# Input products of a state-space scan: turned on TensorE with the factor B as a diagonal matrix, instead of scaled first and then turned

## The chip, the core and the metric

One core of a Trainium2 chip runs the whole program. The metric is the device time of one execution in microseconds (us); lower is better. The engines are named PE (TensorE; PEld is its weight load), DVE (VectorE), ACT (ScalarE), POOL (GpSimd) and SP (SyncE, which here only issues transfers).

## What is computed

Four residual layers on x of shape 2 x 1024 x 128: a selective state-space layer, a product with the signs of a 128 x 128 weight, a gated scan layer, and the sign product again, each on normalised x. The change lies in the first of them:

```python
xr = x @ in_proj_w + in_proj_b
x_in, res = (xr[..., :D_INNER], xr[..., D_INNER:])
...
xc = jax.nn.silu(xc)
proj = xc @ x_proj_w + x_proj_b
d_raw, Bm, Cm = jnp.split(proj, 3, axis=-1)
delta = jax.nn.softplus(d_raw @ dt_proj_w + dt_proj_b)
A = -jnp.exp(A_log)
dA = jnp.exp(delta[..., None] * A)
dBx = (delta * xc)[..., None] * Bm[:, :, None, :]
def step(h, inp):
    dA_t, dBx_t, c_t = inp
    h = dA_t * h + dBx_t
    y = jnp.einsum('bdn,bn->bd', h, c_t)
    return (h, y)
```

There are 256 channels d, 16 states n and 1024 tokens for each of the two sequences. The input product dBx is u = delta * xc, one value for each token and channel, times B, one value for each token and state.

## The kernel before

**Tiling.** The tokens of both sequences are cut into four chunks of 512 (CT), and each chunk makes 16 steps, one for each state n; 64 steps in all (STEPS). The 256 channels are two halves h of 128 partitions, with the tokens of the chunk along the free axis. A step does, for each half: dA = exp(delta * A) by ACT (L713); the input product; the scan along the tokens by DVE (L973), which writes the states hst. Then POOL multiplies the states by C (L528, both halves in one instruction of 128x1024; two steps of the last chunk are left to DVE, L981), and PE turns the eight 128x128 blocks of the result and adds them into two banks yT, so that the sum over n is made in PSUM (L1178), LAG = 4 steps later.

**The input product.** With the tokens along the free axis B would have to be spread over all partitions. One step of each chunk (n = 0, DIRECT) does that: a transfer spreads B (brep), POOL multiplies (L508, bxd), and the scan reads SBUF. The other 15 steps, 60 in all, go a second way. At the start of a chunk u is turned once (L1090 on PE, copied out by ACT in L644), so that uT has tokens on the partitions, in TJ = 4 tiles of 128 tokens x 256 channels; there B is one value per partition (bT). In each step the four tiles are scaled by it into bxT: by ACT in four instructions of 128x256 (L703), or for n = 4, 8 and 12 (BY_POOL) by POOL in one instruction of 128x1024 (L518), three steps ahead (AHEAD). PE then turns the eight blocks back, four into each of two banks of bx (L1165, which calls `turn`, L1003), and the scan of DVE reads these banks. There are N_BXT = 4 buffers of bxT and N_BX = 3 banks of bx: a bank is written again when the scan three halves before has read it.

**The order of the work.** Every engine walks the same list of half steps (`in_order`, L350). Beside the steps it places the tasks of two other stages at half steps that the tables S1 and S2 name: stage 1 prepares the next chunk (normalisation, the projection with convolution taps L1047, B and C L1067, delta L1081, softplus, u), and stage 2 takes the chunk before through the other three layers (its gate products are L1104, its row products L1016 and L1022; `xs`, L893, is the scaled input of the gated layer, made after a chain of small POOL instructions). So PE, DVE, ACT and POOL each run in a fixed order, and each waits on semaphores for the others. bxT[0] serves once more near the end, as the place of a turned x (`turned_x3`).

**What of this the change touches:** L229 (bxT), L512 to L520 (POOL's scaled copy), L641 to L646 (uT), L694 to L705 (ACT's scaled copies), L1157 to L1165 (PE's turns).

Of the kernel before, what the change touches and what calls it, by code (L numbers as in the profile page):

```python
# [7 lines left out]
DI, NS, KC = 256, 16, 4  # L8
# [59 lines left out]
def turned_before(s):  # L68

    return s - direct_before(s)  # L70
# [90 lines left out]
def build(nc, x, in_w, in_b, conv_w, conv_b, xp_w, xp_b, dt_w, dt_b, a_log, d_skip, op_w, op_b,  # L161
# [6 lines left out]
    with ctx:  # L168
        def sb(name, shape):
            return ctx.enter_context(nc.sbuf_tensor(name, shape, fp32))  # L170
# [4 lines left out]
        def sem(name):  # L175
            return ctx.enter_context(nc.semaphore(name))
# [49 lines left out]

        cwb = crep[:, 0, 0:KC * DI // CT, :].rearrange("p a (k d) -> p (a k) d", d=DI)
        brep = sb("brep", [128, N_BREP, CT])
        bxT = sb("bxT", [128, N_BXT, TJ, DI])  # L229
        bxd = sb("bxd", [128, N_BXD, H, CT])  # L230
        dA = sb("dA", [128, N_DA, H, CT])
        hst = sb("hst", [128, N_H, H, CT + TAIL * (NS // N_H)])
# [20 lines left out]
        def bank_plan():  # L253
# [42 lines left out]

        crep_in = [sem(f"crep_in{q}") for q in range(N_CREP)]
        brep_in = [sem(f"brep_in{q}") for q in range(N_BREP)]
        bxT_done, bxT_pool, bx_ready, bxd_done, dA_done, scan_done, hc_done, hcv_done, red_done = (
            sem(n) for n in "bxT_done bxT_pool bx_ready bxd_done dA_done scan_done hc_done hcv_done red_done".split())  # L300

        (s_yev, s_yp, s_yd, s_yg, s_opp, s_x1, s_x1p, s_x1T, s_f1, s_x2, s_nrm, s_nrme, s_inrm, s_sxs, s_xs,
         s_base, s_xsp, s_xsT, s_kz, s_kc, s_wop, s_x3, s_x3p, s_x3T, s_f2, s_x4, s_out) = (
# [41 lines left out]
        def turned_x3(c):  # L345


            return bxT[:, 0].rearrange("p j d -> p (j d)")[:, 0:CT] if c == NCH - 2 else xT[:, :]

        def in_order(stage1, stage2, step):  # L350

# [66 lines left out]
        def _(pool):  # L418
# [79 lines left out]
            def step(s, half):  # L498
                a = s + AHEAD
                if half == 0 and 0 <= a < STEPS and direct(a):  # L500
                    ca, k = a // NS, direct_before(a)
                    pool.wait_ge(brep_in[k % N_BREP], 16 * (k // N_BREP + 1))
                    if k >= N_BXD:
                        pool.wait_ge(scan_done, 2 * direct_step(k - N_BXD) + 2)

                    for t0, t1 in FIRST_PARTS if a == 0 else [(0, CT)]:
                        pool.wait_ge(s_u, s1_through(ca) - (t1 < CT))
                        last = nc.gpsimd.tensor_tensor(bxd[:, k % N_BXD, :, t0:t1], u[:, :, t0:t1],  # L508
                                                       brep[:, k % N_BREP, t0:t1].unsqueeze(1).broadcast_to([128, H, t1 - t0]),
                                                       ALU.mult)  # L510
                    last.then_inc(bxd_done, 1)
                if half == 0 and 0 <= a < STEPS and by_pool(a):  # L512
                    ca, par, t = a // NS, a // NS % 2, turned_before(a)
                    pool.wait_ge(s_uT, 2 * (ca + 1))
                    pool.wait_ge(s_bT, s1_through(ca))
                    if t >= N_BXT:
                        pool.wait_ge(bx_ready, 2 * (t - N_BXT) + 2)
                    nc.gpsimd.tensor_tensor(bxT[:, t % N_BXT], uT[:, par],  # L518
                                            bT[:, par, :, a % NS:a % NS + 1].broadcast_to([128, TJ, DI]),
                                            ALU.mult).then_inc(bxT_pool, 1)  # L520
                if half == 1 and 0 <= s < STEPS and not by_vector(s):
                    c, n = s // NS, s % NS
                    pool.wait_ge(scan_done, 2 * s + 2)
                    q = s // PER_CREP
                    pool.wait_ge(crep_in[q % N_CREP], 16 * (q // N_CREP + 1))
                    if s >= N_HC:
                        pool.wait_ge(red_done, s - N_HC + 1)
                    nc.gpsimd.tensor_tensor(hC[:, s % N_HC], states(s),  # L528
                                            crep[:, q % N_CREP, s % PER_CREP, :].unsqueeze(1).broadcast_to([128, H, CT]),
                                            ALU.mult).then_inc(hc_done, 1)  # L530
# [4 lines left out]
        def _(act):  # L535
# [18 lines left out]
            def stage1(p, now):  # L554
# [60 lines left out]
                if "bT" in now:  # L615
                    act.wait_ge(s_bTp, p + 1)
                    if c >= 2:
                        act.wait_ge(bxT_pool, len(BY_POOL) * (c - 1))
                    columns = tiles(plan["1", p, "bTp"][:, 0:(j1 - j0) * 3 * NS], 3 * NS)
                    nc.scalar.activation(bT[:, par, j0:j1], columns[:, :, NS:2 * NS], ACT.Copy).then_inc(s_bT, 1)  # L620
                for h in range(H):
# [19 lines left out]
                for q in range(j0 // 2, j1 // 2):  # L641
                    if f"uT{q}" in now:
                        act.wait_ge(s_uTp, 2 * c + q + 1)
                        nc.scalar.activation(uT[:, par, 2 * q:2 * q + 2, :],  # L644
                                             plan["1", p, f"uTp{q}"][:, :].rearrange("p (j d) -> p j d", j=2),
                                             ACT.Copy).then_inc(s_uT, 1)  # L646
# [45 lines left out]
            def step(s, half):  # L692
                if not 0 <= s < STEPS:
                    return  # L694
                c, n, par = s // NS, s % NS, s // NS % 2
                if half == 0 and not direct(s) and not by_pool(s):
                    t = turned_before(s)
                    act.wait_ge(s_uT, 2 * (c + 1))
                    act.wait_ge(s_bT, s1_through(c))
                    if t >= N_BXT:  # L700
                        act.wait_ge(bx_ready, 2 * (t - N_BXT) + 2)
                    for j in range(TJ):
                        last = nc.scalar.activation(bxT[:, t % N_BXT, j, :], uT[:, par, j, :], ACT.Copy,  # L703
                                                    scale=bT[:, par, j, n:n + 1])
                    last.then_inc(bxT_done, 1)  # L705
                if half == 1:
                    if n == 0:
                        act.wait_ge(s_delta, s1_through(c))
                        act.wait_ge(s_aneg, 1)
                    if s >= N_DA:  # L710
                        act.wait_ge(scan_done, 2 * (s - N_DA) + 2)
                    for h in range(H):
                        nc.scalar.activation(dA[:, s % N_DA, h, :], delta[:, par, h, :], ACT.Exp,  # L713
                                             scale=aneg[:, h, n:n + 1]).then_inc(dA_done, 1)
# [273 lines left out]
        def _(pe):  # L988
# [167 lines left out]
            def step(s, half):  # L1156
                if half == 0 and 0 <= s < STEPS and not direct(s):  # L1157
                    t = turned_before(s)
                    if by_pool(s):
                        pe.wait_ge(bxT_pool, by_pool_before(s) + 1)  # L1160
                    else:
                        pe.wait_ge(bxT_done, t - by_pool_before(s) + 1)
                    for h in range(H):
                        bank = claim(bx[(2 * t + h) % N_BX], (scan_done, 2 * s + h + 1))
                        turn(bank, bxT[:, t % N_BXT, :, h * 128:(h + 1) * 128], bx_ready)  # L1165
                r = s - LAG
                if half == 1 and 0 <= r < STEPS:

# [40 lines left out]
```

## Time and profile before

| | |
|---|---|
| time, median of 3 runs | 387.64 us (386.41 to 388.16) |
| profiled execution | 388.39 us, span 386.7 us |
| mean granted clock of PE | 0.872 of full speed |
| PE busy | 286.9 us (74%), 1640 matmuls |
| DVE busy | 325.0 us (84%) |
| ACT busy | 245.4 us (63%) |
| POOL busy | 253.7 us (66%) |
| transfers | 22.30 MB, mean 58 GB/s |

The span runs from the first instruction to the last; the time of the execution also holds what lies around it, 1.7 us here. The profile names an operation by its line, what it writes and what it reads. Matmuls are pipelined: the duration of one (about 0.27 us for 128 columns) is longer than the distance to the next, so the cost of a run of matmuls is read from where the run starts and where the next begins. A granted clock of 1.00 is 2.4 GHz, 0.50 is 1.2 GHz, and a value between is a mean over a stretch that holds both.

### The profile page before, as it was taken

The page shows a single profiled execution, that of the slowest core. Times are in us where ns is not written, and L with a number is a line of the kernel's source. Part 1 is how long each engine was busy: PE and PEld are TensorE (multiplying, and loading weights), DVE is VectorE, ACT ScalarE, POOL GpSimd, SP SyncE. Part 2 cuts the span into 40 slices and gives each one's busy share as a digit, 9 for nine tenths or more (in the row PEclk, how much of TensorE's full clock was granted, in tenths as well). Part 3 has the DMA queues.
Part 4 walks back from the last instruction along what each step waited for, and adds up shares of the span by engine and source line. Part 5 has one row for each costly group of instructions (what it writes and reads, how often), then busy time and mean ns, then how long its engine had stood idle before and what let it go on. Part 6 is the DMA issues. An engine that isn't in the chain of part 4 may idle for free.

```text
span 386.7 us, 5087 instructions
## 1 busy us (share of the span) xinstructions
PE 286.9 (74%) x1640; PEld 223.5 (58%) x1640; DVE 325.0 (84%) x454; ACT 245.4 (63%) x477; POOL 253.7 (66%) x169
## 2 busy tenths in 40 slices
PE   6993989374997894186987994187576964989795
PEld 5752566364765673175656763075356953867574
DVE  3559788589969988988998989888999999999456
ACT  1287899991779699083877599177754890732060
POOL 2506888697886588927855689936755988421811
PEclk9896899978898996588998999578988996899979
DMA  7215011402030121020202003020202041000000
GB/s 209 86 46 209 0 65 45 142 1 110 1 108 39 72 93 51 0 108 3 108 0 81 31 21 123 0 109 2 108 2 105 5 117 48 0 2 2 2 27 27
DMA packets 9485, 22.30 MB, mean 58 GB/s; under 512 B 1322, under 2 KB 6420, under 8 KB 7412
## 3 DMA queue, kind: packets, MB, share of 16 engines
q1 hardware_dynamic: 9172, 21.20, 15.6%
q10 hardware_dynamic: 288, 0.79, 0.6%
q8 instruction: 13, 0.21, 0.2%
q14 instruction: 12, 0.10, 0.1%
HBM read 20.68 MB, written 1.31 MB: 57 GB/s over the span
## 4 chain that ended last, share of the span: by engine, by line
PE 35%; DVE 26%; issue 11%; ACT 7%; POOL 6%; DVEq 0%; POOLq 0%; ACTq 0%
DVE hst L973 10%; PE yT L1178 9%; PE bx L1003 8%; DVE xs L893 6%; PE side L1104 5%; PE side L1047 4%; ACT bxT L703 2%; PE side L1016 2%; ACT dA L713 2%; POOL rstd L442 2%; PE side L1003 1%; DVE xln L790 1%; DVE delta L843 1%; POOL hC L528 1%; POOL nrm L453 1%
## 5 line engine op out<-in xcount | busy, mean ns | idle before, releaser
L528 POOL TENSOR_TENSOR hC<-hst,crep 128x1024 f32<-128x1024 f32 x62 | 154.4, 2500 | 61.2 <-DVE hst L973 51.6
L1003 PE MATMUL bx<-ident,bxT 128*128 128x128 f32 x480 | 77.2, 305 | 33.5 <-DVE hst L973 22.9
L1003 PEld LDWEIGHTS bx<-ident,bxT 128*128 128x128 f32 x480 | 62.1, 157 | 56.3 <-DVE hst L973 23.3
L713 ACT ACTIVATE dA<-delta,aneg 128x512 f32<-128x512 f32 x128 | 84.3, 711 | 3.1 <-DVE delta L843 3.1
L703 ACT ACTIVATE bxT<-uT,bT 128x256 f32<-128x256 f32 x192 | 81.3, 497 | 0.1
L973 DVE TENSOR_TENSOR_SCAN hst<-dA,hst,bx 128x512 f32<-128x512 f32 x60 | 72.7, 1258 | 9.1 <-PE bx L1003 9.1
L973 DVE TENSOR_TENSOR_SCAN hst<-dA,bx 128x512 f32<-128x512 f32 x60 | 69.3, 1199 | 10.8 <-PE bx L1003 9.8
L1178 PE MATMUL yT<-ident,hC 128*128 128x128 f32 x512 | 77.0, 302 | 0.0
L1178 PEld LDWEIGHTS yT<-ident,hC 128*128 128x128 f32 x512 | 68.7, 159 | 5.7 <-issue 5.7
L893 DVE TENSOR_SCALAR xs<-xt,mv,sxs 128x128 f32<-128x128 f32 x16 | 27.5, 1774 | 9.7 <-POOL sxs L455 9.7
L653 ACT ACTIVATE xT<-side 128x512 f32<-128x512 f32 (+1 forms) x10 | 5.5, 548 | 47.0 <-PE side L1003 47.0
L1104 PE MATMUL side<-xT,wkg 128*128 128x512 f32 (+1 forms) x62 | 30.2, 592 | 0.0
L1047 PE MATMUL side<-xlnT,wtap 128*128 128x512 f32 (+1 forms) x64 | 28.4, 583 | 0.0
L518 POOL TENSOR_TENSOR bxT<-uT,bT 128x1024 f32<-128x1024 f32 x12 | 28.1, 2340 | 0.0
L439 POOL TENSOR_SCALAR ve<-mv 128x4 f32<-128x4 f32 (+1 forms) x19 | 4.3, 224 | 34.7 <-DVE mv L777 34.3
L1003 PE MATMUL side<-ident,xs 128*128 128x128 f32 x14 | 5.8, 436 | 27.9 <-DVE xs L893 27.9
L442 POOL TENSOR_TENSOR rstd<-ve,powers 128x4 f32<-128x4 f32 (+2 forms) x19 | 20.3, 1066 | 1.6
L1003 PEld LDWEIGHTS side<-ident,xs 128*128 128x128 f32 x14 | 2.4, 172 | 31.4 <-DVE xs L893 17.8
L508 POOL TENSOR_TENSOR bxd<-u,brep 128x1024 f32<-128x1024 f32 (+1 forms) x5 | 9.9, 1983 | 13.9 <-DVE u L848 13.9
L774 DVE BATCH_NORM_STATS2 st<-xt 128x6 f32<-128x128 f32 x64 | 14.2, 280 | 5.3 <-DMA xt<-in_L_attn_a_x_dram 4.8
L1047 PEld LDWEIGHTS side<-xlnT,wtap 128*128 128x128 f32 x64 | 12.6, 209 | 9.3 <-issue 8.5
L471 POOL TENSOR_TENSOR delta<-scc,delta 128x1024 f32<-128x1024 f32 (+1 forms) x4 | 8.7, 2178 | 12.8 <-DVE delta L826 12.8
(168 smaller groups left out, 454.9 us busy)
## 6 DMA issues: line engine op xcount, KB each, us to landing
crep<-bc_scr SPq DMA_DIRECT2D x16, 1024.0 KB, 4.7
xt<-in_L_attn_a_x_dram SPq DMA_DIRECT2D x4, 256.0 KB, 4.0
brep<-bc_scr SPq DMA_DIRECT2D x4, 256.0 KB, 3.0
out_dram<-xt SPq DMA_DIRECT2D x3, 256.0 KB, 6.4
crep<-in_L_attn_a_conv_w_dram ACTq DMA_DIRECT2D x1, 512.0 KB
wkg<-in_L_attn_b_W_ugg_dram SPq DMA_DIRECT2D x1, 384.0 KB, 4.3
win<-_L_attn_a_in_proj_w_dram ACTq DMA_DIRECT2D x1, 256.0 KB, 3.2
out_dram<-xt SPq DMA_DIRECT2D x2, 128.0 KB, 1.8
```

The lines of the kernel that those rows point to most:

```text
L442: nc.gpsimd.tensor_tensor(rstd[i][:, 0:n, j0:j1], ve[i][:, 0:n, j0:j1], powers[:, 0:n, j0:j1], ALU.pow).then_inc(s_rstd[norm_place(i)], 1)
L518: nc.gpsimd.tensor_tensor(bxT[:, t % N_BXT], uT[:, par], bT[:, par, :, a % NS:a % NS + 1].broadcast_to([128, TJ, DI]), ALU.mult).then_inc( ...
L528: nc.gpsimd.tensor_tensor(hC[:, s % N_HC], states(s), crep[:, q % N_CREP, s % PER_CREP, :].unsqueeze(1).broadcast_to([128, H, CT]), ALU.mu ...
L703: last = nc.scalar.activation(bxT[:, t % N_BXT, j, :], uT[:, par, j, :], ACT.Copy, scale=bT[:, par, j, n:n + 1])
L713: nc.scalar.activation(dA[:, s % N_DA, h, :], delta[:, par, h, :], ACT.Exp, scale=aneg[:, h, n:n + 1]).then_inc(dA_done, 1)
L774: nc.vector.bn_stats(st[i][:, j, :], src[:, j, :]).then_inc(s_bst[norm_place(i)], 1)
L893: nc.vector.tensor_scalar(xs[:, j, :], xt[:, c, j, :], mv[NORM2][:, j, 0:1], sxs[:, j:j + 1], ALU.subtract, ALU.mult).then_inc(s_xs, 1)
L973: nc.vector.tensor_tensor_scan(out=states(s)[:, h, :], data0=dA[:, s % N_DA, h, :], data1=src, initial=0.0 if first else kept(s, h), op0=A ...
L1003: last = nc.tensor.transpose(bank[:, j * 128:(j + 1) * 128], src[:, j, :], ident[:, :])
L1047: last = nc.tensor.matmul(bank[:, 0:n], wtap[:, t, h * 128:(h + 1) * 128], xlnT[:, t0 + t:t1 + t], start=(t == 0), stop=(t == KC - 1))
L1104: nc.tensor.matmul(bank[:, 0:t1 - t0], wkg[:, lo:lo + 128], xT[:, t0:t1], start=True, stop=True).then_inc(ready[h], 1)
L1178: last = nc.tensor.matmul(yT[q][:, j * DI + h * 128:j * DI + (h + 1) * 128], hC[:, r % N_HC, h, t:t + 128], ident[:, :], is_transpose=True ...
```

## The change

Instead of scaling uT and turning the scaled copy, PE now multiplies: the stationary operand is the block of uT (128 tokens x 128 channels), the moving operand is a diagonal matrix of B (128 tokens x 128 tokens), so that the product is u, turned, with each token scaled by its B. ACT, or POOL in the same three steps of a chunk, makes the four diagonal matrices of a step (`bdiag`, 128x128 each) by scaling the identity matrix. `bdiag` is half as large as `bxT` was. ACT and POOL no longer wait for uT before they do this; PE does, and the copy of u into uT waits until the chunk two before is through.

```diff
-        bxT = sb("bxT", [128, N_BXT, TJ, DI])
+        bdiag = sb("bdiag", [128, N_BXT, TJ, 128])
...
-            return bxT[:, 0].rearrange("p j d -> p (j d)")[:, 0:CT] if c == NCH - 2 else xT[:, :]
+            return bdiag[:, 0].rearrange("p j d -> p (j d)") if c == NCH - 2 else xT[:, :]
...
-                    pool.wait_ge(s_uT, 2 * (ca + 1))
                     pool.wait_ge(s_bT, s1_through(ca))
                     if t >= N_BXT:
                         pool.wait_ge(bx_ready, 2 * (t - N_BXT) + 2)
-                    nc.gpsimd.tensor_tensor(bxT[:, t % N_BXT], uT[:, par],
-                                            bT[:, par, :, a % NS:a % NS + 1].broadcast_to([128, TJ, DI]),
-                                            ALU.mult).then_inc(bxT_pool, 1)
+                    nc.gpsimd.tensor_tensor(bdiag[:, t % N_BXT], ident[:, :].unsqueeze(1).broadcast_to([128, TJ, 128]),
+                                            bT[:, par, :, a % NS:a % NS + 1].broadcast_to([128, TJ, 128]),
+                                            ALU.mult).then_inc(bdiag_pool, 1)
...
                         act.wait_ge(s_uTp, 2 * c + q + 1)
+                        if c >= 2:
+                            act.wait_ge(bx_ready, 2 * turned_before(NS * (c - 1)))
                         nc.scalar.activation(uT[:, par, 2 * q:2 * q + 2, :],
...
-                    act.wait_ge(s_uT, 2 * (c + 1))
                     act.wait_ge(s_bT, s1_through(c))
                     if t >= N_BXT:
                         act.wait_ge(bx_ready, 2 * (t - N_BXT) + 2)
                     for j in range(TJ):
-                        last = nc.scalar.activation(bxT[:, t % N_BXT, j, :], uT[:, par, j, :], ACT.Copy,
+                        last = nc.scalar.activation(bdiag[:, t % N_BXT, j, :], ident[:, :], ACT.Copy,
                                                     scale=bT[:, par, j, n:n + 1])
-                    last.then_inc(bxT_done, 1)
+                    last.then_inc(bdiag_done, 1)
...
-                        pe.wait_ge(bxT_done, t - by_pool_before(s) + 1)
+                        pe.wait_ge(bdiag_done, t - by_pool_before(s) + 1)
+                    pe.wait_ge(s_uT, 2 * (s // NS + 1))
                     for h in range(H):
                         bank = claim(bx[(2 * t + h) % N_BX], (scan_done, 2 * s + h + 1))
-                        turn(bank, bxT[:, t % N_BXT, :, h * 128:(h + 1) * 128], bx_ready)
+                        for j in range(TJ):
+                            last = nc.tensor.matmul(bank[:, j * 128:(j + 1) * 128],
+                                                    uT[:, s // NS % 2, j, h * 128:(h + 1) * 128],
+                                                    bdiag[:, t % N_BXT, j, :], start=True, stop=True)
+                        last.then_inc(bx_ready, 1)
```

No instruction changes its place: on every engine the new instruction stands where the old one stood. PE's list at the end of the first chunk, from the turn of the next chunk's normalised x to that next chunk's first burst of input products (its step n = 1), before:

```order
L1003 MATMUL side<-ident,xln 128x128 [waits s_xln,s_abs1]
L1003 MATMUL side<-ident,xln 128x128 x3
L1178 MATMUL yT<-ident,hC 128x128 [waits hc_done]
L1178 MATMUL yT<-ident,hC 128x128 x7
L1047 MATMUL side<-xlnT,wtap 128x512 [waits s_wtap,s_xlnT,s_uT]
L1053 MATMUL side<-early,cw 128x3 [waits s_early,s_corr]
L1047 MATMUL side<-xlnT,wtap 128x512 x3
L1003 MATMUL bx<-ident,bxT 128x128 [waits scan_done,bxT_done]
L1003 MATMUL bx<-ident,bxT 128x128 x3
```

and with the change:

```order
L1003 MATMUL side<-ident,xln 128x128 [waits s_xln,s_abs1]
L1003 MATMUL side<-ident,xln 128x128 x3
L1183 MATMUL yT<-ident,hC 128x128 [waits hc_done]
L1183 MATMUL yT<-ident,hC 128x128 x7
L1047 MATMUL side<-xlnT,wtap 128x512 [waits s_wtap,s_xlnT,s_uT]
L1053 MATMUL side<-early,cw 128x3 [waits s_early,s_corr]
L1047 MATMUL side<-xlnT,wtap 128x512 x3
L1167 MATMUL bx<-bdiag,uT 128x128 [waits scan_done,s_uT,bdiag_done]
L1167 MATMUL bx<-bdiag,uT 128x128 x3
```

Only the operands of the last two rows and the wait for uT (s_uT) are new; the tap products (L1047) that stand ahead already waited for s_uT, through the bank that they write.

## Rows read from the trace of the kernel before

**Rows 1.** The page, busy time (us, share of the span) and instructions by engine.
```profile
PE 286.9 (74%) x1640; PEld 223.5 (58%) x1640; DVE 325.0 (84%) x454; ACT 245.4 (63%) x477; POOL 253.7 (66%) x169
```

**Rows 2.** Waits of all engines: us in total, times, longest us.
```profile
DVE hst L973 <- PE bx L1003: 18.9, 14, 3.2
PE bx L1003 <- ACT bxT L703: 10.2, 6, 5.5
```

**Rows 3.** Windows: us, busy (count) of PE, PEld, DVE, ACT, POOL; granted clock, DMA.
```profile
38.60:347.00 308.40, 228.90 (x1344) 178.54 (x1344) 274.53 (x299) 214.69 (x410) 225.64 (x117) 0.87 0.15 53
...
sum 170.50, PE 166.24 PEld 130.24 DVE 149.73 ACT 131.19 POOL 123.50; mean PE 13.85 PEld 10.85 DVE 12.48 ACT 10.93 POOL 10.29
...
sum 31.20, PE 4.64 PEld 2.08 DVE 27.15 ACT 6.03 POOL 29.99; mean PE 1.55 PEld 0.69 DVE 9.05 ACT 2.01 POOL 10.00
```

**Rows 4.** PE's groups by line and form: busy us, mean ns | idle before.
```profile
L1003 PE MATMUL bx<-ident,bxT 128*128 128x128 f32 x480 | 77.2, 305 | 33.5 <-DVE hst L973 22.9 <-ACT bxT L703 10.2
L1022 PE MATMUL side<-fft,xT 128*128 128x128 f32 x52 | 7.2, 276 | 0.1
L1016 PE MATMUL side<-opw,yg 128*128 128x128 f32 x56 | 7.1, 278 | 0.8 <-issue 0.8
```

**Rows 5.** PE's timeline: start, us, count, idle before and its releaser.
```profile
76.68 1.97 PE L1003 MATMUL bx<-ident,bxT 128*128 128x128 f32 x8 [5.52 <-ACT bxT L703]
...
80.15 1.92 PE L1003 MATMUL bx<-ident,bxT 128*128 128x128 f32 x8
81.86 1.46 PE L1178 MATMUL yT<-ident,hC 128*128 128x128 f32 x8
83.15 1.04 PE L1003 MATMUL bx<-ident,bxT 128*128 128x128 f32 x8
...
217.14 1.95 PE L1016 MATMUL side<-opw,yg 128*128 128x128 f32 x16
218.93 1.35 PE L1003 MATMUL bx<-ident,bxT 128*128 128x128 f32 x8
...
232.42 1.04 PE L1003 MATMUL bx<-ident,bxT 128*128 128x128 f32 x8
233.29 1.04 PE L1178 MATMUL yT<-ident,hC 128*128 128x128 f32 x8
```

**Rows 6.** ACT's and POOL's groups by line and form: busy us, mean ns.
```profile
L713 ACT ACTIVATE dA<-delta,aneg 128x512 f32<-128x512 f32 x128 | 84.3, 711 | 3.1 <-DVE delta L843 3.1
L703 ACT ACTIVATE bxT<-uT,bT 128x256 f32<-128x256 f32 x192 | 81.3, 497 | 0.1
...
L518 POOL TENSOR_TENSOR bxT<-uT,bT 128x1024 f32<-128x1024 f32 x12 | 28.1, 2340 | 0.0
L466 POOL TENSOR_TENSOR xt<-xt,opb 128x512 f32<-128x512 f32 x4 | 7.8, 1950 | 0.9 <-DVE xln L790 0.9
```

**Rows 7.** ACT's timeline at the start of the second chunk: the copy of uT.
```profile
99.43 1.09 ACT L644 ACTIVATE uT<-side 128x512 f32<-128x512 f32 x2 [10.94 <-PE side L1090]
```

**Rows 8.** DVE's timeline: start, us, count, idle before and its releaser.
```profile
113.06 2.45 DVE L973 TENSOR_TENSOR_SCAN hst<-dA,hst,bx 128x512 f32<-128x512 f32 x2 [3.23 <-PE bx L1003]
...
127.39 2.73 DVE L811 SCALAR_TENSOR_TENSOR sres<-scd,scc 128x1024 f32<-128x1024 f32 x1
...
142.62 1.28 DVE L973 TENSOR_TENSOR_SCAN hst<-dA,hst,bx 128x512 f32<-128x512 f32 x1 [1.34 <-PE bx L1003]
...
165.31 2.45 DVE L973 TENSOR_TENSOR_SCAN hst<-dA,hst,bx 128x512 f32<-128x512 f32 x2 [1.52 <-PE bx L1003]
...
181.50 2.45 DVE L973 TENSOR_TENSOR_SCAN hst<-dA,hst,bx 128x512 f32<-128x512 f32 x2 [1.82 <-PE bx L1003]
...
201.78 1.19 DVE L802 SCALAR_TENSOR_TENSOR xc<-scd,sca 128x1024 f32<-128x1024 f32 x1
...
231.41 1.22 DVE L973 TENSOR_TENSOR_SCAN hst<-dA,bx 128x512 f32<-128x512 f32 x1 [1.28 <-PE bx L1003]
...
267.83 2.33 DVE L973 TENSOR_TENSOR_SCAN hst<-dA,bx 128x512 f32<-128x512 f32 x2 [0.86 <-PE bx L1003]
```

More of the change, by code:

```diff
@@ L298, in build @@
         brep_in = [sem(f"brep_in{q}") for q in range(N_BREP)]
-        bxT_done, bxT_pool, bx_ready, bxd_done, dA_done, scan_done, hc_done, hcv_done, red_done = (
-            sem(n) for n in "bxT_done bxT_pool bx_ready bxd_done dA_done scan_done hc_done hcv_done red_done".split())
+        bdiag_done, bdiag_pool, bx_ready, bxd_done, dA_done, scan_done, hc_done, hcv_done, red_done = (
+            sem(n) for n in "bdiag_done bdiag_pool bx_ready bxd_done dA_done scan_done hc_done hcv_done red_done".split())
         (s_yev, s_yp, s_yd, s_yg, s_opp, s_x1, s_x1p, s_x1T, s_f1, s_x2, s_nrm, s_nrme, s_inrm, s_sxs, s_xs,
@@ L617, in stage1 @@
                     if c >= 2:
-                        act.wait_ge(bxT_pool, len(BY_POOL) * (c - 1))
+                        act.wait_ge(bdiag_pool, len(BY_POOL) * (c - 1))
                     columns = tiles(plan["1", p, "bTp"][:, 0:(j1 - j0) * 3 * NS], 3 * NS)
@@ L1159, in step @@
                     if by_pool(s):
-                        pe.wait_ge(bxT_pool, by_pool_before(s) + 1)
+                        pe.wait_ge(bdiag_pool, by_pool_before(s) + 1)
                     else:
-                        pe.wait_ge(bxT_done, t - by_pool_before(s) + 1)
+                        pe.wait_ge(bdiag_done, t - by_pool_before(s) + 1)
+                    pe.wait_ge(s_uT, 2 * (s // NS + 1))
                     for h in range(H):
                         bank = claim(bx[(2 * t + h) % N_BX], (scan_done, 2 * s + h + 1))
-                        turn(bank, bxT[:, t % N_BXT, :, h * 128:(h + 1) * 128], bx_ready)
+                        for j in range(TJ):
[3 more added lines that the diff above has]
+                        last.then_inc(bx_ready, 1)
                 r = s - LAG
```

## The prediction

> **What bounds the kernel now.** I read the page's busy shares first. DVE is busiest (84%), PE next (74%) [rows 1], so neither is full over the span and the question is which of them ends last where. The list of waits answers half of it: DVE waits for a bank of input products 14 times, 18.9 us in all, and PE waits for ACT's scaled copies 10.2 us [rows 2]. So PE is already late for DVE in places, and it is rarely ACT that makes it late. The windows give the other half. From the first burst of input products at 38.6 us to 347 us, where the last sums are through, PE is busy 228.9 of 308.4 us [rows 3], 79.5 idle. Twelve stretches of this loop, 170.5 us together, hold 166.2 us of PE's work: there it runs without a pause, and counted off its timeline 42 of the 60 bursts lie in them. Three other stretches, where a chain of small POOL instructions and DVE's slow `xs` make the input of the gated layer, last 31.2 us with PE busy for 4.6: PE's list stands still there, whatever a burst costs. So the kernel is balanced: DVE sets the time in most steps, PE in the twelve stretches, with little slack between them.
>
> **The price of a burst.** A burst is the eight blocks of one step. Today it is eight turns: one that starts at 232.42 is followed by the next work at 233.29, 0.87 us [rows 5]. The new burst is eight plain fp32 products of the same 128x128 shape. The trace has such products. The program has 32 of them in ffn (L1022) and 64 in the row products with opw and wout; the profile counts 52 in its first L1022 group and 56 in its first L1016 group, the rest under other tiles [rows 4]: two passes for each product, against 480 records for 480 turns. Sixteen passes, eight products, run from 217.14 to 218.93, 1.79 us [rows 5]. So a burst costs **1.79 instead of 0.87, 0.92 us more, and 60 of them 55 us of PE**. At the half clock a turned burst takes 1.71 us (80.15 to 81.86 [rows 5]); a plain one should double too, 3.5 us, 1.8 more (an estimate from these rows).
>
> By the rows a plain fp32 block costs twice a turned one. The Trainium skill, "TensorE: Matmul & The Clock Gate", section Terms, calls the transpose mode four times faster for fp32. By that a burst would cost 3.5 us at full clock and the sixty 157 us more of PE; the rows here are of both kinds of the same shape, so the sum goes by them.
>
> **ACT and POOL.** ACT's copy is 497 ns for 256 columns, and an activation of 512 is 711 [rows 6]: 0.84 ns a column, so 128 columns take about 390. Four a step save 0.43 us, 48 steps 20 us of an engine that is 63% busy [rows 1]. POOL's product of 128x1024 takes 2.34 us on average; for 128x512 the nearest rows are half of that and 1.95 of L466 [rows 6], so 0.4 to 1.2 us less, 12 times. POOL's gain matters where DVE is held up beside it: at 127.39 an L811 takes 2.73 us where L802, the same operation and shape, takes 1.19 at 201.78 [rows 8], and POOL runs a scaled copy meanwhile. I take 1.3 us for that one place; nothing to 1.5 is possible.
>
> **The new wait.** PE now waits for uT. What is queued behind it on PE is all of its list, the sums of yT first, which POOL waits for. At the second chunk uT is ready at 100.5 [rows 7], and PE first has a turn of xln, two sums of yT and four tap products to do, which themselves wait for s_uT already: nothing. At the other chunks the burst of n = 1 stands behind the same kind of work. If that cover were gone, the price would be the copy, 1.1 us, four times. ACT's new wait is for bursts of the chunk two before, long done: nothing. ACT and POOL may make bdiag earlier now, but a slot is still freed only four bursts back, so this brings nothing either.
>
> **Where the 55 us land.** Bounds first. If PE filled all idle time of the loop except that of the three POOL chains, it would need 228.9 + 55.2 + 26.6 = 310.7 us against 308.4: **+2**. If it filled none: **+55**, and more at the half clock. Between them I went through the twelve stretches: how long each bank is ready before its scan starts (its lead), how much later PE now is, and what is left where DVE, or the stage that ends the stretch, has to wait.
> - Up to 84 us: five bursts back to back, the first at half clock, push stage 1's projection by 4.1; six shorter ACT copies (2.6) are ahead of its next chain, and the wait of 5.52 at 76.68 [rows 5] takes part of the rest: +1.8.
> - 96 to 128: PE makes DVE wait 3.23 at 113.06 already [rows 8]; five bursts, half of one at half clock, less leads: +2.9, minus the 1.3 of L811: +1.6.
> - 133 to 150: PE is late by 1.34 at 142.62 [rows 8], but earlier scans have leads of 1 to 2 us: +0.7.
> - 164 to 184: two bursts at half clock that DVE waits for (1.52 at 165.31, 1.82 at 181.50 [rows 8]); the first half-bank costs 0.85 more each: +1.6.
> - 208 to 234: from the product with wout on PE doesn't pause. Four bursts ahead of the one that DVE waits 1.28 for at 231.41 [rows 8] add 3.7, its own first bank half of 0.92; leads and a short wait of PE swallow some 2.4 of it (my reading of the timeline): +1.8, and it carries on into the POOL chain through x2.
> - 253 to 275: the pattern of 164 again, with the wait of 0.86 at 267.83 [rows 8] for a burst at half clock: +2.3.
> - 293 to 316: DVE is full and takes 2.4 us a step for two scans; PE needs 1.74 today, 2.66 afterwards, so it becomes the slower by 0.3 a step: six bursts, +1.5.
> - 328 to 347: the last four bursts, one at half clock, run straight into the last sums of yT, whose end starts the tail: +2.8.
>
> Sum: 1.8 + 1.6 + 0.7 + 1.6 + 1.8 + 2.3 + 1.5 + 2.8 = **14.1 us**; 13 us of the other bursts and the rest of these lie beside DVE's work or in waits of PE. The profiled execution took 388.39 us, so 402.5; it stands 0.75 above the median of 387.64, so about **402** on that scale. After it the wait of DVE for banks should be what is late next.
>
> **The rivals.**
> - *PE becomes the bound throughout* (0.18). DVE and PE are coupled by three banks, so leads may not survive: once PE falls behind in a stretch, each step costs PE's time, and all 42 bursts are exposed: 42 x 0.92 = 39, 427 us; with half of it 408. For it: outside the three POOL chains PE would be busy 279 of 277 us at today's pace. Against it: the leads, and waits of PE after most stretches, the longest outside the chains near the 5.52 of [rows 5]. It decides if DVE's waits for banks more than double. I take 415 to 435.
> - *The clock pays for it: faster* (0.07). The loop's clock is 0.87 [rows 3], so 80 us of it are at half clock; the POOL chains hold some 25 of these idle, and of the rest PE works perhaps three quarters, some 40 us, which at full clock would take 20. If longer bursts fill the waits of PE after which the clock is found low, then 402.5 - 20 = 382. This decides if more than 14 us come back, so if nearly every fall outside the POOL chains goes. Against it: those three chains stay, and a fall comes after each. A sharper form says that turns leave the clock down and products lift it; but at 81.86 to 83.15, after nothing but turns since 76.68, the clock goes up: the same burst takes 1.92 us at 80.15 and 1.04 at 83.15 [rows 5]. The Trainium skill, "TensorE: Matmul & The Clock Gate", Part 4, says that the full clock doesn't engage for transpose mode; by that rule this rival would be likelier, but those rows speak against it.
> - *One pass suffices: the change doesn't cost what it seems to* (0.03). If the product with the diagonal ran in one pass like a turn, PE would have nothing more to do, and ACT's and POOL's gains would show: some 3 to 5 us in the first chunk and at L811, 384. Every plain product here has two passes, so little.
> - *All hidden* (0.07). If all leads are longer than I read them, the lower bound of +2 holds, less L811: 387 to 390.
> - *The plain product is four times a turn* (0.03): 2.6 more for each of 42 exposed bursts, 109, near 497.
>
> **How the numbers follow.** My forecast (0.62) covers 392 to 416: down to a quarter of the terms, up to twice them. With the second case it holds 0.80, so the range goes from 392 to 426; what it leaves out is the faster and hidden cases, the top of the second, and the last. A measurement of this kernel can tell about 0.5%, 2 us, from no change. Slower by more: 0.62 + 0.18 + 0.03 = 0.83; the same: 0.07; faster: 0.07 + 0.03 = 0.10.
>
> **What would show it.** In the profile after: 960 records of the new product at about 0.11 us from one to the next, and a burst of 1.8 us; PE's busy time up by 40 to 60 us; ACT's copies near 390 ns and POOL's at 1.2 to 1.9 us; DVE's wait for banks up from 18.9 to 30 or more; PE's wait for ACT's copies nearly gone; the three POOL chains as long as before. I am wrong if a burst takes 0.9 us, if the loop's clock rises above 0.93 and the span shrinks, or if DVE's wait for banks stays below 20 us.

## The result, and the profile after

| | before, run beside it | after |
|---|---|---|
| time, median of 4 runs | 387.86 us | 401.29 us (399.68 to 402.39) |
| ratio | | 1.0351, 95% interval 1.0301 to 1.0401 |
| profiled execution | 388.39 us, span 386.7 us | 400.38 us, span 398.7 us |
| mean granted clock of PE | 0.872 | 0.901 |

The change makes the kernel 13.4 us slower. The forecast was 402 us, with a range of 392 to 426. Ratios are of executions in the faster of two states; one of the ten of the kernel that changes steps 4, 8 and 12 (395.07 us) was in the slower one, so it counts in that median and not in the ratio.

The first view is the page after: busy time of each engine, then the chain of waits that ended last, by engine and by line.

```profile
PE 327.7 (82%) x2120; PEld 272.3 (68%) x2120; DVE 322.9 (81%) x454; ACT 225.3 (57%) x477; POOL 244.3 (61%) x169
...
PE 57%; DVE 22%; issue 8%; POOL 7%; ACT 4%; DMA 1%; DVEq 0%; POOLq 0%; ACTq 0%
```

Against [rows 1] PE has 480 records and 40.8 us more, ACT 20.1 us less, POOL 9.4 less. PE now leads DVE, and 57% of the chain lies on it. The groups by line and form (busy us, mean ns, idle before) give the new prices:

```profile
L1167 PE MATMUL bx<-bdiag,uT 128*128 128x128 f32 x960 | 129.8, 292 | 11.2 <-DVE hst L973 9.0 <-ACT bdiag L703 2.2
...
L703 ACT ACTIVATE bdiag<-ident,bT 128x128 f32<-128x128 f32 x192 | 60.7, 389 | 0.2 <-PE bx L1167 0.2
L517 POOL TENSOR_TENSOR bdiag<-ident,bT 128x512 f32<-128x512 f32 x12 | 17.4, 1454 | 0.0
```

The 960 records stand where 480 stood [rows 4]: two passes for each product. ACT's copy is 389 ns and POOL's 1.45 us, against 497 and 2340 [rows 6]. PE's timeline after (start, us, count) gives the burst, once at full clock and once at half:

```profile
170.36 3.62 PE L1167 MATMUL bx<-bdiag,uT 128*128 128x128 f32 x16
173.77 1.91 PE L1183 MATMUL yT<-ident,hC 128*128 128x128 f32 x8
...
226.54 1.95 PE L1167 MATMUL bx<-bdiag,uT 128*128 128x128 f32 x16
228.33 1.04 PE L1183 MATMUL yT<-ident,hC 128*128 128x128 f32 x8
```

From the start of a burst to the next work it is 228.33 - 226.54 = 1.79 us, and 3.41 at half clock; the turned burst took 0.87 and 1.71 [rows 5]. The loop as a window (columns as in [rows 3]), with the same work from the first burst to the last sums, and the stretches of the first two POOL chains:

```profile
39.40:360.00 320.60, 270.70 (x1824) 227.61 (x1822) 273.07 (x300) 195.02 (x409) 216.38 (x117) 0.90 0.15 51
158.20:170.00 11.80, 1.40 (x3) 0.55 (x3) 9.99 (x5) 1.29 (x3) 11.35 (x9) 0.53 0.00 0
249.60:262.20 12.60, 1.48 (x4) 0.63 (x5) 10.53 (x6) 2.03 (x5) 11.97 (x9) 0.56 0.00 0
```

PE's work in the loop grew by 41.8 us and the loop by 12.2; the other 29.6 us went into PE's idle time, which fell from 79.5 to 49.9. In these two POOL chains nothing changed: PE still stands. The list of waits (us in total, times, longest) shows what is late now:

```profile
DVE hst L973 <- PE bx L1167: 34.0, 26, 4.2
...
ACT tgi L662 <- PE side L1104: 17.4, 6, 4.3
POOL hC L527 <- PE yT L1183: 15.3, 7, 5.9
...
ACT sca L580 <- PE side L1047: 15.1, 5, 4.5
```

DVE's wait for banks rose from 18.9 to 34.0 [rows 2]. DVE's timeline after holds the waits where [rows 8] has them, and two new ones:

```profile
104.79 2.33 DVE L973 TENSOR_TENSOR_SCAN hst<-dA,bx 128x512 f32<-128x512 f32 x2 [2.87 <-PE bx L1167]
119.40 2.45 DVE L973 TENSOR_TENSOR_SCAN hst<-dA,hst,bx 128x512 f32<-128x512 f32 x2 [4.15 <-PE bx L1167]
132.53 1.88 DVE L811 SCALAR_TENSOR_TENSOR sres<-scd,scc 128x1024 f32<-128x1024 f32 x1
148.86 1.28 DVE L973 TENSOR_TENSOR_SCAN hst<-dA,hst,bx 128x512 f32<-128x512 f32 x1 [2.35 <-PE bx L1167]
172.41 1.28 DVE L973 TENSOR_TENSOR_SCAN hst<-dA,hst,bx 128x512 f32<-128x512 f32 x1 [2.38 <-PE bx L1167]
189.82 2.45 DVE L973 TENSOR_TENSOR_SCAN hst<-dA,hst,bx 128x512 f32<-128x512 f32 x2 [2.60 <-PE bx L1167]
241.00 1.22 DVE L973 TENSOR_TENSOR_SCAN hst<-dA,bx 128x512 f32<-128x512 f32 x1 [2.47 <-POOL hC L527]
278.96 2.33 DVE L973 TENSOR_TENSOR_SCAN hst<-dA,bx 128x512 f32<-128x512 f32 x2 [1.05 <-PE bx L1167]
```

3.23 at 113.06 became 4.15, 1.34 became 2.35, 1.52 became 2.38, 1.82 became 2.60, 0.86 became 1.05. The wait at 104.79 is new in size. At 241.00, where DVE waited 1.28 for a bank, it now waits 2.47, and the row names POOL, whose hC (238.61 to 240.96) has to read a buffer of hst first. PE's bank was due at the same moment: its burst starts at 239.70, and the scans at 232.29 and 236.20 began 1.3 us after the bursts at 231.00 and 234.90. So the wait is no longer than the bank alone would make it.

**Where the time is lost.** The same DVE instruction is compared in both traces. After's first projection already runs 0.84 us later, in the loads of the start, before any changed instruction; the last column but one takes that off.

| start of | before | after | later by | less 0.84 | forecast, summed |
|---|---|---|---|---|---|
| L848, u of the second chunk | 86.43 | 86.90 | 0.47 | -0.37 | 1.8 |
| L811 | 127.39 | 132.53 | 5.14 | 4.30 | 3.4 |
| L826 | 149.53 | 155.77 | 6.24 | 5.40 | 4.1 |
| L914, gated scan | 189.55 | 197.88 | 8.33 | 7.49 | 5.7 |
| L884 | 232.54 | 242.13 | 9.59 | 8.75 | 7.5 |
| L914 | 275.81 | 286.72 | 10.91 | 10.07 | 9.8 |
| L884 | 314.55 | 325.24 | 10.69 | 9.85 | 11.3 |
| L914 | 345.49 | 357.89 | 12.40 | 11.56 | 14.1 |

The table's sum, 11.6, is smaller than the 13.4 of the medians: the two profiled executions lie 12.0 us apart, start-up included. The sum comes near the forecast, but not every step does: more is lost by 190 us, less after 270.

### The profile page after: what moved, and what is told of

Its sections match the earlier page's. It is cut to its first block, busy times and chain, and to the rows that moved or that the text cites. A ratio compares the mean times of both kernels' runs of the same rounds, so it can differ in the third digit from the quotient of the medians.

```text
span 398.7 us, 6047 instructions
## 1 busy us (share of the span) xinstructions
PE 327.7 (82%) x2120; PEld 272.3 (68%) x2120; DVE 322.9 (81%) x454; ACT 225.3 (57%) x477; POOL 244.3 (61%) x169
## 4 chain that ended last, share of the span: by engine, by line
PE 57%; DVE 22%; issue 8%; POOL 7%; ACT 4%; DMA 1%; DVEq 0%; POOLq 0%; ACTq 0%
PE bx L1167 21%; PE yT L1183 9%; PE side L1047 7%; DVE xs L893 6%; DVE hst L973 5%; PE side L1104 4%; PE side L1016 3%; DVE xln L790 3%; PE side L1003 2%; POOL hC L527 2%; POOL rstd L442 2%; PE side L1067 2%; PE side L1058 1%; DVE delta L843 1%; ACT dA L713 1%
## 5 line engine op out<-in xcount | busy, mean ns | idle before, releaser
L1167 PEld LDWEIGHTS bx<-bdiag,uT 128*128 128x128 f32 x960 | 124.3, 207 | 27.7 <-issue 15.1
L1167 PE MATMUL bx<-bdiag,uT 128*128 128x128 f32 x960 | 129.8, 292 | 11.2 <-DVE hst L973 9.0
L973 DVE TENSOR_TENSOR_SCAN hst<-dA,bx 128x512 f32<-128x512 f32 x60 | 70.2, 1203 | 21.9 <-PE bx L1167 15.2
L1183 PE MATMUL yT<-ident,hC 128*128 128x128 f32 x512 | 70.3, 284 | 0.0
L1183 PEld LDWEIGHTS yT<-ident,hC 128*128 128x128 f32 x512 | 62.3, 148 | 5.7 <-issue 5.4
L703 ACT ACTIVATE bdiag<-ident,bT 128x128 f32<-128x128 f32 x192 | 60.7, 389 | 0.2 <-PE bx L1167 0.2
L893 DVE TENSOR_SCALAR xs<-xt,mv,sxs 128x128 f32<-128x128 f32 x16 | 26.6, 1717 | 9.7 <-POOL sxs L455 9.7
L1047 PE MATMUL side<-xlnT,wtap 128*128 128x512 f32 (+1 forms) x64 | 28.5, 583 | 0.0
L1047 PEld LDWEIGHTS side<-xlnT,wtap 128*128 128x128 f32 x64 | 12.7, 211 | 8.9 <-issue 8.2
L517 POOL TENSOR_TENSOR bdiag<-ident,bT 128x512 f32<-128x512 f32 x12 | 17.4, 1454 | 0.0
```

The source lines that it names most:

```text
L517: nc.gpsimd.tensor_tensor(bdiag[:, t % N_BXT], ident[:, :].unsqueeze(1).broadcast_to([128, TJ, 128]), bT[:, par, :, a % NS:a % NS + 1].bro ...
L703: last = nc.scalar.activation(bdiag[:, t % N_BXT, j, :], ident[:, :], ACT.Copy, scale=bT[:, par, j, n:n + 1])
L893: nc.vector.tensor_scalar(xs[:, j, :], xt[:, c, j, :], mv[NORM2][:, j, 0:1], sxs[:, j:j + 1], ALU.subtract, ALU.mult).then_inc(s_xs, 1)
L973: nc.vector.tensor_tensor_scan(out=states(s)[:, h, :], data0=dA[:, s % N_DA, h, :], data1=src, initial=0.0 if first else kept(s, h), op0=A ...
L1047: last = nc.tensor.matmul(bank[:, 0:n], wtap[:, t, h * 128:(h + 1) * 128], xlnT[:, t0 + t:t1 + t], start=(t == 0), stop=(t == KC - 1))
L1167: last = nc.tensor.matmul(bank[:, j * 128:(j + 1) * 128], uT[:, s // NS % 2, j, h * 128:(h + 1) * 128], bdiag[:, t % N_BXT, j, :], start=T ...
```

## The experiments

The theory is that of the prediction: PE's longer bursts cost the time, and ACT's and POOL's shorter copies bring next to nothing. The first three runs take the change apart by engine, the others by place. "Before" in a ratio is the kernel before on the same chip, whose median was 388.3 to 388.4 us throughout; us gained or lost are the ratio less 1, times 388.4.

### The relief alone: one pass instead of two

```diff
-    last = nc.tensor.matmul(bank[:, j * 128:(j + 1) * 128], uT[...], bdiag[:, t % N_BXT, j, :], start=True, stop=True)
+    last = nc.tensor.transpose(bank[:, j * 128:(j + 1) * 128], uT[...], ident[:, :])
```

This is the changed kernel with PE turning uT itself, so the factor B is left out of the input product; ACT and POOL still make bdiag, and PE waits for it.

> The changed kernel, but PE turns the blocks of uT with the identity in one pass each instead of multiplying them with bdiag; bdiag is still made and waited for. The factor B is left out of the products. Theory (the whole loss is PE's second pass): the burst is back at 0.87 us and only the shorter copies of ACT and POOL remain, so 383 to 388 us. Rival A (the new wait for uT, or the new order of ACT's work, costs by itself): 391 or more. Rival B (the shorter copies are worth a lot and PE's cost is near 25 us): below 380.

Measured: 385.61 us (385.27 to 385.92), ratio 0.9926 (0.9910 to 0.9942), clock 0.858. So 20 us less of ACT and 9 of POOL are worth 2.9 us at the end when PE's work stays. In its list of waits DVE still waits for banks as before, 17.9 against 18.9 [rows 2]:

```profile
DVE hst L973 <- PE bx L1167: 17.9, 13, 3.2
...
PE bx L1167 <- ACT bdiag L703: 8.6, 4, 2.8
```

### The longer burst alone: plain products on the kernel before

```diff
-    turn(bank, bxT[:, t % N_BXT, :, h * 128:(h + 1) * 128], bx_ready)
+    for j in range(TJ):
+        last = nc.tensor.matmul(bank[:, j * 128:(j + 1) * 128],
+                                bxT[:, t % N_BXT, j, h * 128:(h + 1) * 128], ident[:, :], start=True, stop=True)
+    last.then_inc(bx_ready, 1)
```

> The kernel before, with its scaled copies of full width, but the turns of bxT are made as plain products with the identity, two passes each. Theory: the PE part of the change alone; 13 to 14 us of loss plus the 1 to 4 us that the shorter copies give back, so 402 to 406 us. Rival B: 410 or more. If the second pass is not the cause: near 388.

Measured: 401.84 us (399.76 to 404.25), ratio 1.0352 (1.0297 to 1.0407), clock 0.900. This is just under what was expected. With the full-size copies the kernel loses as much as the whole change does. So PE's part is the whole loss as far as the intervals tell, which could hide a difference of some 2 us; the 2.9 us that the shorter copies are worth alone are not to be seen beside it. Its list of waits has the 34 us of the change:

```profile
DVE hst L973 <- PE bx L1166: 34.1, 23, 4.2
```

### The same length out of turns

```diff
+    for j in range(TJ):
+        nc.tensor.transpose(bank[:, j * 128:(j + 1) * 128],
+                            bxT[:, t % N_BXT, j, h * 128:(h + 1) * 128], ident[:, :])
     turn(bank, bxT[:, t % N_BXT, :, h * 128:(h + 1) * 128], bx_ready)
```

Each block is turned twice into the same place, so a burst is again sixteen passes, none a plain product.

> The kernel before, with each of the eight turns of a burst made twice into the same place: as many passes of PE as with the change, all of them turns. Theory (PE's time is what counts, whatever the kind of pass): within 2 us of the run with plain products on full copies, 401 to 406 us, and the same mean clock within 0.01. Rival C (products lift the clock and turns do not): the clock stays near 0.87 or falls, and the time is 5 us or more above that run.

Measured: 401.01 us (399.16 to 402.12), ratio 1.0318 (1.0285 to 1.0351), clock 0.901. The kind of pass matters neither for the time nor for the clock: 0.901 with turns, 0.900 and 0.901 with products. The Trainium skill, "TensorE: Matmul & The Clock Gate", Part 4, says that the full clock doesn't engage in transpose mode. By that the doubled turns should have had a lower clock than the products; these runs show none, so the measurement decides.

### By place: one function says which steps go the new way

The other kernels are the kernel before with a switch at the three places of the change (ACT's copy, POOL's copy, PE's burst), and the waits that belong to it:

```diff
+def diagonal(s):
+    return s < NS          # the steps named below
...
+    if not diagonal(s):
         turn(bank, bxT[:, t % N_BXT, :, h * 128:(h + 1) * 128], bx_ready)
+        continue
+    for j in range(TJ):
+        last = nc.tensor.matmul(bank[:, j * 128:(j + 1) * 128], uT[...], bxT[:, t % N_BXT, j, 0:128], start=True, stop=True)
+    last.then_inc(bx_ready, 1)
```

**The first chunk, all 15 bursts** (`s < NS`):

> The diagonal way in the first chunk's 15 bursts only, the old way in the other 45. By the changed kernel's trace, where the first chunk ends no later than before: 387 to 389 us. By the forecast's term of the first chunk (+1.8): 389 to 391. If the loss is spread evenly over the bursts: 391.

Measured: 393.77 us, ratio 1.0133 (1.0111 to 1.0155), 5.2 us. A miss: the trace after, in which the second chunk's u is 0.4 us early once the start is taken off, had led me to expect next to nothing. The milestone was the wrong one, as the traces show. POOL's run of four products with C at the chunk's end starts at 80.60 before and at 83.84 here, and DVE's xln beside it ends when POOL is through, not when its own turn comes. DVE's timeline, first before, then here:

```profile
89.62 5.20 DVE L790 TENSOR_SCALAR xln<-xt,mv,rstd 128x128 f32<-128x128 f32 x4
```

```profile
90.52 7.26 DVE L802 TENSOR_SCALAR xln<-xt,mv,rstd 128x128 f32<-128x128 f32 x4
97.70 4.67 DVE L985 TENSOR_TENSOR_SCAN hst<-dA,bx 128x512 f32<-128x512 f32 x4
```

An early start is thus waited away, and POOL's late start is passed on. It comes from ACT, whose second half of the tap products waits 4.53 us for PE behind the first bursts in the changed kernel, against 2.23 before (ACT's timelines, before and after). With one pass this wait is 3.37, because ACT comes to it sooner, so what counts is when ACT starts: 51.52 against 49.01, of which 0.84 is the start-up.

```profile
49.01 0.69 ACT L581 ACTIVATE sca<-side,hcb 128x512 f32<-128x512 f32 x1 [2.23 <-PE side L1047]
```

```profile
51.52 0.69 ACT L580 ACTIVATE sca<-side,hcb 128x512 f32<-128x512 f32 x1 [4.53 <-PE side L1047]
```

**Steps 14 and 15**, the chunk's last two bursts:

> The diagonal way in the last two bursts of the first chunk only (steps 14 and 15), which stand where PE comes back from a pause at half clock and runs on without one into the next chunk. Theory (the first chunk's loss of 5.5 us sits in these two bursts, because nothing behind them takes it up): 391 to 394 us, most of what all 15 bursts cost. Rival (the loss is the sum of equal shares): 389.

Measured: 390.17 us, ratio 1.0041 (1.0023 to 1.0059), 1.6 us. Less than the theory expected: the two bursts behind xln, at half clock in part, are a share of the loss, not the whole of it.

**Steps 5 to 13**:

> The diagonal way in steps 5 to 13 of the first chunk only, where PE before waited for ACT's copies (5.5 us in one piece). Theory (PE has room there and ACT's shorter copies are on the path, but the next chunk's start is held by POOL and takes the gain away): 386 to 389 us. Rival (the forecast's +1.8 for the chunk's first part): 390. If the gain carries through: 385.

Measured: 386.87 us, ratio 0.9971 (0.9957 to 0.9985), 1.1 us faster. Here PE stands between bursts [rows 5] and waits for ACT; that wait falls from 10.2 [rows 2] to 3.5 us over the run, so the longer burst is covered and the shorter copies show.

**Steps 4, 8 and 12 of every chunk**, where POOL makes the copies:

> The diagonal way only in the 12 bursts whose copy POOL makes (n = 4, 8, 12). POOL's instruction falls from 2.3 to 1.5 us; 12 bursts of PE are 0.92 longer. Theory (PE's passes cost about 0.2 us a burst at the end, POOL's relief frees DVE beside it at one or two places): 387 to 391 us. If POOL's relief is what held DVE up: 384 to 386. If every one of the 12 is exposed: 399.

Measured: 390.58 us, ratio 1.0045 (1.0023 to 1.0067), 1.7 us slower with 12 of the 60 bursts. POOL's shorter copies don't pay for PE's longer bursts even where POOL makes them.

**The second chunk**:

> The diagonal way only in the second chunk's 15 bursts (steps 17 to 31). By the changed kernel's trace the delay grows from about 5 to 8 us there; by the forecast's terms for this part (its share of +1.6, +0.7 and +1.6): 391 to 392 us. If the second chunk alone has slack that the delay of the first takes away: 389 or less.

Measured: 390.62 us, ratio 1.0066 (1.0040 to 1.0092), 2.6 us, a little less than the theory's 391 to 392.

**Steps 1 to 4**, the bursts beside the first projection:

> The kernel before with the diagonal way only in steps 1 to 4, the first four bursts, which run back to back beside stage 1's projection. Theory (these bursts delay the tap products, so ACT's and POOL's part of stage 1, and POOL's run of products with C at the first chunk's end passes the delay on): most of what the first chunk alone costs (5.5 us) comes from here; with 5 to 13 at -1.2 and 14 and 15 at +1.8 that leaves +4 to +5, 391.5 to 393; POOL's L471 starts 2 us or more later than before's 75.84 and the scan of step 18 by 3 or more. Rival (the loss of the first chunk is PE's work at its end, so only all 15 together cost it): +0 to +1.5, 388 to 389.5, L471 later by under 1 us.

Measured: 390.07 us, ratio 1.0034 (1.0020 to 1.0049), 1.3 us. This lies between the two expectations. The mechanism is there: POOL's run starts at 82.67, 2.1 us later than before, and L802 (115.67 before) 3.1 later, 0.5 of each from the start-up. But four of these bursts make no more than a quarter of the chunk's loss by the medians. Steps 1 to 4, 5 to 13 and 14 and 15 together come to 1.3 - 1.1 + 1.6 = 1.8 us, all 15 at once to 5.2: within the chunk the losses don't add up.

**The third chunk**:

> The kernel before with the diagonal way only in chunk 2's 15 bursts. Theory (the places add up: the whole change costs 13.4, chunk 0 alone 5.5 and chunk 1 alone 2.4, so chunks 2 and 3 share 5.5): +2 to +3.5, 390 to 391.5. Rival (each chunk is paid for only because the one before it has already used up the leads): +0 to +1, 388 to 389.

Measured: 392.70 us, ratio 1.0110 (1.0092 to 1.0128), 4.3 us, above the theory's 2 to 3.5.

**The fourth chunk**:

> The kernel before with the diagonal way only in chunk 3's 15 bursts, the last of which run straight into the last sums of yT and the tail. Theory (the places add up): +2 to +3.5, 390 to 391.5, with the last sums of yT 2 to 3 us later than before. Rival (only the whole change exposes these): +0 to +1, 388 to 389.

Measured: 389.29 us, ratio 1.0021 (1.0005 to 1.0038), 0.8 us, as the rival expected, and not because earlier chunks had used up the leads: the four chunks alone make 5.2 + 2.6 + 4.3 + 0.8 = 12.9 of the 13.4 us, so from chunk to chunk the losses do add up. Why this one is small stands in PE's timelines at the product with wout, first of the kernel before, then here:

```profile
293.21 2.73 PE L1016 MATMUL side<-wout,tgo 128*128 128x128 f32 x16 [2.99 <-DVE tgo L929]
295.73 1.91 PE L1178 MATMUL yT<-ident,hC 128*128 128x128 f32 x8
297.44 1.19 PE L1003 MATMUL side<-ident,ysb 128*128 128x128 f32 x8
```

```profile
293.16 2.02 PE L1028 MATMUL side<-wout,tgo 128*128 128x128 f32 x16 [1.61 <-DVE tgo L941]
295.02 1.04 PE L1199 MATMUL yT<-ident,hC 128*128 128x128 f32 x8
295.89 1.04 PE L1015 MATMUL side<-ident,ysb 128*128 128x128 f32 x8
```

Before, PE stands 2.99 us ahead of it and the clock is found low (0.68 granted from 293.20 to 298.50); from the product's start to the turn of ysb it takes 4.23 us. With the longer bursts ahead PE stands 1.61 us, the clock is full (1.00), and the same work takes 2.73: 1.5 us come back. The whole change has this too: its product runs at 304.11 in 2.02 us. The other profiles agree: in the four kernels with sixteen passes to every burst of the fourth chunk PE stands 1.61 to 2.19 us there and the product takes 2.02 us in three, 2.57 with the plain products; in nine with turns there, before among them, PE stands 2.99 us and the product takes 2.73 to 3.75. The pause alone doesn't settle it: plain products stand 2.19 us, the whole change 2.17. After the product, from 303.56 to 314.55 in time of before, the bursts lose 1.3 us in both, close to the 1.5 of the forecast.

### A version that keeps the good places

Steps 5 to 13 of the first chunk, and steps 27 and 43, go the new way:

> The kernel before with the diagonal way only in steps 5 to 13 of the first chunk and in steps 27 and 43, places where PE waits anyway and ACT's shorter copies may show. Theory (there the longer bursts lie beside other work and the shorter copies bring what little they can): 385.5 to 387, a ratio of 0.994 to 0.998. Rival (the -1.2 us of steps 5 to 13 was chance): 388 to 389, a ratio of 1.000 to 1.002.

Measured: 387.60 us, ratio 0.9974 (0.9963 to 0.9985), 1.0 us faster than before: inside the expected ratio, a little above the expected time. The two added steps bring nothing over steps 5 to 13 alone. No version that makes the whole computation is clearly faster than these two; the gain is a quarter of a per cent.

## Why the prediction was right, and where it was not

**What bounded the kernel** was read rightly. PE was late for DVE already, had 79.5 us of idle time in the loop, and took 29.6 us of the new work there; the rest showed. Two of the three POOL chains stayed as long as they were; the third became shorter, as told below.

**The price of a burst**, 1.79 us and 3.5 at half clock, was measured at 1.79 and 3.41. The bursts take 52.6 us more of PE (129.8 against 77.2 [rows 4]), near the forecast's 55; PE as a whole takes 40.8 more, in part because other work ran more often at full clock: the unchanged sums yT fell from 302 to 284 ns each, 6.7 us together. Doubling the turns gave the same loss, so it is the number of passes that costs.

**ACT and POOL**: the prices (389 ns; 1.45 us) lie where they were put. The relief at L811 was 0.85 us (2.73 to 1.88) where I took 1.3, but 127.39 isn't the only such place. DVE's timelines show two more, first before, then after:

```profile
215.70 2.73 DVE L811 SCALAR_TENSOR_TENSOR sres<-scd,scc 128x1024 f32<-128x1024 f32 x1
...
321.23 6.75 DVE L893 TENSOR_SCALAR xs<-xt,mv,sxs 128x128 f32<-128x128 f32 x4 [0.89 <-POOL sxs L455]
```

```profile
222.63 1.88 DVE L811 SCALAR_TENSOR_TENSOR sres<-scd,scc 128x1024 f32<-128x1024 f32 x1
...
331.93 5.90 DVE L893 TENSOR_SCALAR xs<-xt,mv,sxs 128x128 f32<-128x128 f32 x4 [0.89 <-POOL sxs L455]
```

POOL makes a scaled copy beside each of the three, and each is 0.85 us shorter. With the second chunk alone only the one at 127.39 gets shorter, with the third only the one at 215.70, with the fourth only xs; plain products and doubled turns, with full-size copies, shorten none. So the relief is there, 2.5 us in all where I took 1.3. In the time of the whole kernel no run shows it beside PE's longer bursts; alone, the shorter copies bring 2.9 us, just under the 3 to 5 of the rival *one pass suffices*.

**The new wait** for uT costs nothing: no burst waits for uT in the list of waits, and the run with one pass, which has this wait, is faster than before.

**The terms by place** were right in sum, 14.1 against 13.4 by the medians and 11.6 in the table, and that is in part luck: errors offset each other.
- *Up to 84* and *96 to 128* were split wrongly: 1.8 and 1.6 against -0.4 and 4.7. I followed the projection to u and took what is early or late there as what reaches the scans. POOL's run of four products stands between, and DVE's xln waits beside it. Together they are 4.3 instead of 3.4. The 4.7 also hides a gain that I didn't foresee: L802 takes 1.20 at 121.77 where it took 3.38 at 115.67 (rows in the last section). So what the bursts lose there was put too low by more than the 3.1 that the table shows.
- *133 to 150* and *164 to 184* were 1.1 and 2.1 instead of 0.7 and 1.6. Up to here 5.7 was forecast and 7.5 measured.
- *208 to 234* was 1.3 instead of 1.8, and the table hides two things in it. From L941 (210.30 before) to L875 (220.60) the delay falls from 7.8 to 6.1: 0.84 before L811, since wout's product ran at half clock in part in the profile of before and at full clock afterwards, and 0.8 by the shorter L811. Then it rises by 3.4 to L884, more than the forecast; 3.2 of that are the waits ahead of the scans, 0.44, 1.57 and 2.47 against one of 1.28.
- *253 to 275* was 1.3 instead of 2.3; the third chunk alone, though, loses 4.3 where its two terms were 4.1.
- *293 to 316* and *328 to 347* were the largest miss: 4.3 forecast, 1.5 measured, 0.8 alone. The bursts lose nearly what they were to lose: 1.3 instead of 1.5, and from the end of xs (327.90 before, 337.75 after) to L914 2.55 instead of 2.8, as PE filled its idle time (20.00 of 20.00 us busy from 328 in the run of the fourth chunk alone, 18.30 before). What the prediction lacked are the two gains between them: the clock gives back 1.5 at wout, and xs 0.85.

**The rivals.** *PE the bound throughout* would have doubled DVE's waits; 34.0 is short of 37.8, and the loss is a third of 39. *The clock pays for it* was partly true: a mean clock of 0.872 over 386.7 us means 2 x 0.128 x 386.7 = 99 us at half clock, and 0.901 over 398.7 means 79, so 20 us less. How much of that PE would have worked in isn't shown; the one place where the runs show a return that goes with the longer bursts is worth 1.5 us. It was wrong to make this all or nothing; as a part of the forecast it would have lowered the last terms. Its sharper form, that turns leave the clock down, fell with the doubled turns. *The plain product four times a turn* fell with the 1.79 us, *one pass* with the 960 records, and *all hidden* with the 13.4 us.

**What stays open.** Why all 15 bursts of the first chunk lose 5.2 us when the three parts make 1.8. In their profiles, when L802 starts (115.67 before), the three parts are later by 3.1, 1.8 and -0.5, start-up included, and all 15 by 5.5. The rest opens near wout's first product: from L802 at 201.78 to L811 at 215.70 each of the three parts gains 1.4 us on before, and all 15 lose 0.3. The product takes 2.02 us in the three, 2.92 in the one and 2.56 before, though nothing close to it was changed in any of them. Whether the kernel or chance sets the clock there, no run separates.

## What to carry to other kernels

Replacing work on two engines with slack by work on the engine whose stretches have none costs time, even where both of the others are relieved: price the new operation from the trace, then ask in each stretch who waits for whom. Follow a delay to the engine that gates the next stage, not to the instruction that comes first in the code: here POOL's run of products decided, and a milestone just ahead of it misled by over 4 us. And a sum that comes out right doesn't show that its terms were: compare them place by place, gains too. If such an exchange is wanted, make it in the steps where the loaded engine stands still; here that was one chunk's middle, and worth a quarter of a per cent.

## What the hardware showed that was not expected

- Which of two instructions starts first, by a tenth of a microsecond, decided here which of them was held up. L802 of DVE and hC of POOL start almost together near 116 us. Rows of both engines' timelines, before and after:

```profile
115.67 3.38 DVE L802 SCALAR_TENSOR_TENSOR xc<-scd,sca 128x1024 f32<-128x1024 f32 x1 [0.16 <-ACT scd L589]
...
115.59 2.37 POOL L528 TENSOR_TENSOR hC<-hst,crep 128x1024 f32<-128x1024 f32 x1 [1.04 <-DVE hst L973]
```

```profile
121.77 1.20 DVE L802 SCALAR_TENSOR_TENSOR xc<-scd,sca 128x1024 f32<-128x1024 f32 x1
...
121.93 3.26 POOL L527 TENSOR_TENSOR hC<-hst,crep 128x1024 f32<-128x1024 f32 x1 [3.70 <-DVE hst L973]
```

In ten kernels POOL starts 0.08 to 0.09 us ahead, while L802 still waits 0.16 for ACT, and L802 takes 3.4 us. In the four with sixteen passes to the second chunk's bursts the scan before is later and L802 needn't wait: it starts 0.16 ahead and takes 1.20, and hC takes 3.26.
- DVE's xln, four instructions of 128x128, took 5.20 us before and 7.26 after the change at the first chunk's end, and its end follows the end of POOL's run beside it: POOL's four products and bxd end at 94.2 and 97.0 us, xln at 94.8 and 97.3. The same four take 1.10 us at 178.42 of the trace after, where POOL is idle.
- A place without any changed instruction moves by a microsecond or more from profile to profile. The start-up alone differs by up to 1.5 us. The product with wout near 208 us took 2.56 us before, in part at half clock (0.76 granted from 207.70 to 214.90), and 2.02 at full clock in the run that changes the fourth chunk only, after the same pause of PE (2.76 and 2.77). Terms of that size can't be told from one profile; medians of several runs could.
